# Writing out the tile loop and moving the embedding transposes of a recommendation tower

**Profile.** The page is one execution under the profiler, slowest core; times in us unless marked ns, Lnnn a source line. Parts: engine busy times, 40 slices in busy tenths (PEclk is TensorE's granted clock), DMA queues, the critical chain, the costliest instruction groups (busy, mean ns, idle before and its releaser), DMA issues.

```text
span 616.5 us, 20240 instructions
## 1 busy us (share of the span) xinstructions
PE 535.4 (87%) x7518; PEld 467.5 (76%) x7518; DVE 427.8 (69%) x1105; ACT 440.9 (72%) x1882; POOL 401.5 (65%) x434
## 2 busy tenths in 40 slices
PE   1579788989999988989799889999889899999777
PEld 0466677888887868878688868888688788888576
DVE  4487787787778758787577866777577778777502
ACT  1387778887878848788587867788587878788421
POOL 5777777777777777777777777477674767700040
PEclk9999899999999989999899998999899999999978
DMA  7311514242333314232142423223242423202010
GB/s 221 98 30 27 106 27 86 50 73 60 65 71 56 78 30 87 47 72 62 34 82 48 86 48 66 61 37 75 47 78 46 68 63 59 65 16 59 2 25 1
DMA packets 102308, 37.18 MB, mean 60 GB/s; under 512 B 79680, under 2 KB 95145, under 8 KB 101962
## 3 DMA queue, kind: packets, MB, share of 16 engines
q1 hardware_dynamic: 88019, 21.99, 16.0%
q0 software_dynamic: 13760, 13.84, 12.7%
q10 hardware_dynamic: 440, 0.05, 0.1%
HBM read 27.11 MB, written 8.36 MB: 58 GB/s over the span
## 4 chain that ended last, share of the span: by engine, by line
PE 57%; ACT 22%; DVE 10%; issue 7%; DMA 1%; POOL 1%; ACTq 1%; SPq 0%; DVEq 0%
PE p_y L577 12%; PE p_y L566 12%; PE p_mlp L473 9%; PE p_out L442 9%; ACT y0sq L766 9%; PE p_z L502 6%; DVE emb_lo L887 5%; PE p_mlp L481 3%; DVE y0s L1015 3%; ACT sd_sb L770 2%; ACT h_sb L714 2%; ACT top_in L798 2%; ACT sd_sb L754 2%; DVE r_sb L1012 2%; ACT zt L736 1%
## 5 line engine op out<-in xcount | busy, mean ns | idle before, releaser
L384 POOL DMA_INDIRECT emb<-in_rows,idx_sb x416 | 393.7, 946 | 144.7 <-issue 124.9
L766 ACT ACTIVATE y0sq<-p_y 104x128 f32<-104x128 f32 x512 | 135.0, 285 | 27.4 <-PE p_y L566 22.6
L577 PE MATMUL p_y<-mix_sb,y0s 105*128 105x128 f32 x1024 | 140.4, 281 | 1.3 <-DVE y0s L1015 1.3
L577 PEld LDWEIGHTS p_y<-mix_sb,y0s 105*128 105x128 f32 x1024 | 130.0, 197 | 1.9 <-DVE y0s L1015 1.9
L566 PE MATMUL p_y<-ws_hi,emb_hi 128*104 128x256 f32 x256 | 84.3, 329 | 44.0 <-DVE emb_lo L887 32.0
L766 ACT ACTIVATION_READ_ACCUMULATOR y0sq<-p_y 104x1 f32 x512 | 110.3, 216 | 0.0
L1004 DVE SCALAR_TENSOR_TENSOR nbuf<-p_y,gs_out,r_sb 128x512 f32<-128x512 f32 x128 | 96.2, 752 | 4.5
L736 ACT COPY zt<-p_z 128x136 f32<-128x136 f32 x128 | 51.3, 401 | 58.8 <-PE p_z L502 58.0
L1015 DVE TENSOR_TENSOR y0s<-p_y,r_sb 104x512 f32<-104x512 f32 x128 | 88.5, 692 | 4.4
L473 PE MATMUL p_mlp<-top_in,w_sb 128*128 128x128 f32 x600 | 88.2, 288 | 1.6 <-ACT top_in L798 1.6
L781 ACT ACTIVATE y1sq<-p_y,gs_out 128x512 f32<-128x512 f32 x128 | 87.2, 681 | 1.4 <-PE p_y L577 1.3
(11 more groups left out here) (135 smaller groups left out, 758.3 us busy)
## 6 DMA issues: line engine op xcount, KB each, us to landing
z_pairs<-zt SPq DMA_DIRECT2D x60, 136.0 KB
emb<-in_rows,idx_sb POOLq DMA_INDIRECT x416, 2.5
zs<-z_pairs SPq DMA_DIRECT2D x60, 64.0 KB
dense_x<-in_dense SPq DMA_DIRECT2D x16, 128.0 KB
top_in<-in_dense SPq DMA_DIRECT2D x15, 128.0 KB, 2.1
zs<-z_pairs SPq DMA_DIRECT2D x45, 32.0 KB
wl_raw<-in_wl_pairs SPq DMA_DIRECT2D x1, 1280.0 KB, 6.7
w_sb<-in_w SPq DMA_DIRECT2D x1, 1280.0 KB, 9.7
```

The costliest lines, as they stand in the source:

```text
L384: nc.gpsimd.indirect_dma_start(emb[b][:, i, h, :], None, rows, bass.IndirectOffsetOnAxis(ap=idx[:, b, blk:blk + 1], axis=0),).then_inc(row ...
L577: last = nc.tensor.matmul(p_y1[m][:, g * P:(g + 1) * P], y0s[m][:, g, :], mix_sb[:].rearrange("r j p -> r (j p)"), start=True, stop=True)
L766: last = nc.scalar.activation(y0sq[:, m, g, :], p_y0[m][0:ROWS, g * E:(g + 1) * E], ACT.Square, accum_out=ss[:, m, g:g + 1])
```

**Timings so far.**

| | before |
|---|---|
| median of three executions | 619.79 us |
| profiled execution | 618.45 us |
| its span | 616.5 us |
| PE busy | 535.4 us (87%) |
| PEld busy | 467.5 us (76%) |
| ACT busy | 440.9 us (72%) |
| DVE busy | 427.8 us (69%) |
| POOL busy | 401.5 us (65%) |
| chain that ended last | PE 57%, ACT 22%, DVE 10%, issue 7% |

**Computes.**

```python
e = jnp.stack([tbl_f[ids[:, f]] for f in range(26)], axis=1)       # 2048 x 26 x 64
x = layer_norm(dense_t @ Wd.T, gd, bd)
y = layer_norm(jnp.einsum('bnd,ed->bne', sparse_t, Ws), gs, bs)    # sparse_t is e
y = jnp.einsum('bne,pn->bep', y, Wsi)
y = layer_norm(y, gsi, bsi)
y = jnp.swapaxes(y, 1, 2)
T = jnp.concatenate([x[:, None, :], y], axis=1)
Z = jnp.einsum('bnd,bmd->bnm', T, T)
Zflat = Z[:, TRIL_I, TRIL_J]
out = layer_norm(Zflat @ Wl.T, gl, bl)
...
h = jnp.concatenate([z, r_dense_t], axis=1)
h = jnp.maximum(h @ W_top1 + b_top1, 0.0)
h = jnp.maximum(h @ W_top2 + b_top2, 0.0)
y = h @ W_top3
```

**Modification.** On TensorE, ScalarE and VectorE all tiles are written out. The transposes of a batch go from ahead of Z in an odd step to behind Z in the even step before it; the copy and the subtraction stay in the odd step, but come first there on ScalarE, and behind the nbuf operation and ahead of y0s on VectorE. The pairs product takes two chunks in each of its three steps, where it took three, one and two. Top layer 3 is issued ahead of Z also behind the last tile; there its copy on ScalarE comes ahead of the last Z's copy and DMA issues, VectorE makes `top_in` in ScalarE's place, and the 28 last moves are dealt out 12, 12 and 4 to the queues of GpSimd, SyncE and ScalarE (they were 14, 10 and 4).

```diff
-WL_STEPS = {0: (0, 1, 2), 1: (3,), 2: (4, 5)}
+WL_STEPS = {0: (0, 1), 1: (2, 3), 2: (4, 5)}
...
-LAST_QUEUES = ["pool", "sp", "pool", "act", "sp", "pool", "sp", "pool"]
+LAST_QUEUES = ["pool", "sp", "act", "pool", "sp", "pool", "sp"]
...
-        def walk(engine, pair):
-            pair(0)
-            pair(1)
-            with engine.Fori(2, LAST_PAIR) as it:
+        def walk(pair):
+            for it in range(TILES // 2):
                 pair(it)
-            pair(LAST_PAIR)
...
             def before_z(it, b, k):
 
                 t = tile_no(it, b)
-                if k % 2 == 1 and k < 7 and exists(t):
-                    embed_transposes(t, b, (k + 1) // 2)
-                if k == 7 and exists(t + 1):
-                    embed_transposes(t + 1, 1 - b, 0)
...
-                if k == 1 and exists(t - 3):
-                    top3_matmul(t - 3)
...
             def behind_z(it, b, k):
 
                 t = tile_no(it, b)
+                if k % 2 == 0 and k < 6 and exists(t):
+                    embed_transposes(t, b, k // 2 + 1)
+                if k == 6 and exists(t + 1):
+                    embed_transposes(t + 1, 1 - b, 0)
...
                 if exists(t):
                     before_z(it, b, k)
+                if k == 1 and exists(t - 3):
+                    top3_matmul(t - 3)
                 if is_chunk(s - 2):
                     z_matmul(s - 2, k)
...
             # ScalarE
             def step(it, b, k):
                 t = tile_no(it, b)
                 s = t * CHUNKS + k
+                if k % 2 == 1 and k < 7 and exists(t):
+                    embed_copy(t, (k + 1) // 2)
+                if k == 7 and exists(t + 1):
+                    embed_copy(t + 1, 0)
                 if is_chunk(s - 2):
                     act.wait_ge(v1_ready, at_least(s - 1))
...
-                if k % 2 == 1 and k < 7 and exists(t):
-                    embed_copy(t, (k + 1) // 2)
-                if k == 7 and exists(t + 1):
-                    embed_copy(t + 1, 0)
-
                 if is_chunk(s - 1):
...
+                if k == 1 and is_last(t - 1):
+                    y_copy(t - 3)
                 if is_chunk(s - 2):
                     z_copy(it, b, k)
...
-                if k == 1 and exists(t - 3):
+                if k == 1 and exists(t - 3) and exists(t):
                     y_copy(t - 3)
-                if k == 2 and exists(t - 2):
+                if k == 2 and exists(t - 2) and exists(t):
                     act.wait_ge(z_tp, at_least(t - 1))
...
             # VectorE
+                if k % 2 == 1 and k < 7 and exists(t):
+                    embed_rest(t, (k + 1) // 2)
+                if k == 7 and exists(t + 1):
+                    embed_rest(t + 1, 0)
                 if is_chunk(s):
                     m = k % 2
                     dve.wait_ge(sd0_ready, at_least(s + 1))
...
-                if k % 2 == 1 and k < 7 and exists(t):
-                    embed_rest(t, (k + 1) // 2)
-                if k == 7 and exists(t + 1):
-                    embed_rest(t + 1, 0)
                 if is_chunk(s - 1):
...
+                if k == 2 and is_last(t - 1):
+                    dve.wait_ge(z_tp, LAST)
+                    for kc in range(ZK):
+                        last = nc.vector.tensor_scalar(top_in[:, kc, :], p_mlp[:, kc * P:(kc + 1) * P], c("gl", kc),
+                                                       c("bl", kc), ALU.mult, ALU.add)
+                    last.then_inc(z_t_ready, 1)
```

More of the change, by code:

```diff
@@ L647, in last_tile @@
                 last.then_inc(top3_mm, 1)
-            walk(pe, pair)
+            walk(pair)
             for k in range(CHUNKS):
@@ L840, in last_tile @@
                 y_copy(LAST)
-            walk(act, pair)
+            walk(pair)
             for k in range(CHUNKS):
@@ L1075, in last_tile @@
                                         ALU.add, ALU.max).then_inc(last_h2_dve, 1)
-            walk(dve, pair)
+            walk(pair)
             for k in range(CHUNKS):
```

**Effect.** The kernel now needs 5.6% less time.

The changed kernel takes 585.28 us (median of four executions, 583.63 to 586.36), against 619.62 us of the kernel before in executions beside it. The ratio is 0.9438 with a 95% interval of 0.9397 to 0.9479, so 34 us are gone. The profiled execution took 583.63 us, its span 581.8 us.

A forecast was written before the change was run, and what follows sets the result against it. The prediction took TensorE to bound the steady stretch; terms of 11 + 11.4 + 3 + 3 = 28 us were to bring 619.8 us to about 591 us, with a range of 579 to 606 us.

The forecast's parts named there:

- 11 us (embeddings): Even steps of the steady stretch: reordering transposes, copy and subtraction gains 11 us of y0's 25.3 us wait.
- 11.4 and 3 us (loop): Four loop back edges on TensorE: writing them out gains 11.4 us of waits and 3 us of slower matmuls.
- 3 us (end): Kernel end: putting the copy of y ahead of four DMA issues gains about 3 of 3.40 us TensorE idle.
- TensorE bounds the steady stretch: Steady stretch: TensorE's matmuls are busy for 87% of the span, and what it loses is mostly three waits.
- the four waits of 11.4 us: y0 waits in four places for nothing the profile shows; taken for loop jumps, 11.4 us, gone when written out.
- 3 us for slow matmuls: Matmuls just behind a loop jump run slower for a while; estimated gain 3 us.
- the wait for the low half: y0 in even steps waits for the embeddings' low half, 25.3 us in 36 places; claimed to go, partly gained.
- I take 45% of the 25.3 us, 11 us: Even steps: share of y0's wait counted as gained, since ScalarE hands over later and Z's nbuf wait grows.
- The rival, 645 us: Odd steps: ScalarE sets the pace, adding 65 us against some 40 us removed; slower by over 0.5%, chance 0.05.

**Why the prediction was right in sum and wrong in its parts.**

The main cause of the measured gain is the loop. Written out alone, it takes the kernel from 619.76 to 603.26 us, 16.5 us; put back into the changed kernel it costs 19.5 us, of a change that gained 34.3 us. The four parts, each undone by itself in the changed kernel, cost 19.5 (loop), 7.6 (dealing of the pairs product), 5.3 (end) and 2.4 us (embedding order), together 34.8 us. That this meets the 34.3 us so closely says little, as each figure is known to 2 to 4 us only.

The prediction added 11 us (embeddings), 11.4 and 3 us (loop) and 3 us (end) to 28 us. That the sum came out near the 34.3 us is in part luck: the 8.6 us too much for the embeddings stand against the 7.6 us of the dealing, which was not in it.

That TensorE bounds the steady stretch, and that its waits are what can be gained: right in the main. But neither its busy time nor the sum of its waits was a good measure. Over ten tiles the changed kernel needs 331.26 us and the one with the old embedding order 333.77 us, and yet the busy time of the matmuls is higher in the faster one, 318.64 against 315.17 us; that of the weight loads is 279.56 against 281.02 us. The Trainium skill ("Trainium Kernel Development and Optimization", Performance Expectations) calls matmul busy time a bad metric of how close a kernel is to roofline, because matmuls are pipelined, and the busy share of weight loads a good one; this trace agrees, with the 3.47 us by which the first rose as the time fell. The waits misled in the same way: over these ten tiles the matmuls of the changed kernel wait 6.3 us less than with the old embedding order (12.2 against 18.5 us), and 2.5 us are gained.

That the four waits of 11.4 us are the loop's back edges and go with it: right, and shown by the run with the loop alone written out, where 0.7 us of them is left. The Trainium skill ("Runtime: NRT & Kernel Launch", Instruction fetch mechanics) says that a taken branch to code outside the fetched window stalls the engine until that code is loaded; the trace agrees, with waits of 2.5 to 3.2 us at the back edges of the kernel with the loop put back, and with three or four loads of 16 KB in the profile's instruction queue in the 12 us around each of them, where four stretches of 12 us between them have one or two; which load ends which wait is not shown. The term of the sum, 11.4 us and 3 us for slow matmuls, was too small: 16.5 to 19.5 us were measured. The 3 us were mis-sized; the four long tiles of the kernel before last 4.3 us longer than the others on average (38.2 against 33.9 us), of which 2.9 us are the wait (11.4 us in four), so that some 6 us are left for the matmuls behind the four waits.

That the wait for the low half goes, and that only a part of its 25.3 us is gained, because the copy and the subtraction now hold up nbuf (the normalised y1, which Z needs) and y0s: right in its mechanism, wrong in its size. The step that failed is "I take 45% of the 25.3 us, 11 us". It was worth 2.4 us, within the noise: with transposes, copy and subtraction in their old places the changed kernel takes 587.64 us in place of 585.28 us. ScalarE's squares, its root and VectorE's y0s are on the chain with either order; only the place where TensorE waits for them moved, from y0 to the transposes of zn (the normalised pairs product) and to Z, whose wait for nbuf rose from 6.5 to 16.0 us. A second reason lies in the first tiles: there the chain of the changed kernel runs on the gathers, and with half of the gathers replaced by plain copies it takes 580.88 us, 4.4 us less. Between 30 and 170 us its matmuls wait 3.4 us for gathered rows, those of the kernel with the old order not at all; of a lead of 3.5 us at the third tile's x statistics (64.51 against 67.97 us) 0.5 us is left at the sixth (164.40 against 164.87 us).

That the end gains 3 us: right in kind, mis-sized. The end as it was costs 5.3 us. From the last Z's copy to the first matmul of top layer 1 takes 6.3 us with it and 1.9 us in the changed kernel, so 4.3 us are the shorter path. The 40 matmuls of that layer take 7.56 us with the old end and 4.73 us in the changed kernel, but 7.55 us also with the new end and the loop put back, so this difference is not shown to be the old end's.

What the sum left out is the dealing of the pairs product, which the prediction did not speak of: 7.6 us, as the changed kernel with three, one and two chunks in its steps takes 592.89 us. Over the ten steady tiles 5.5 us of it are seen (336.78 against 331.26 us), and 3.5 us with the old embedding order (337.28 against 333.77 us), so the dealing does not owe its worth to the embeddings. Nine matmuls ahead of Z in an even step delayed ScalarE, which hands over the operands of the next Z and y0, while the odd step behind had too few matmuls to cover that: the chain left TensorE there, and with six and six it stays.

The rival, 645 us with ScalarE setting the pace of all odd steps, did not come: ScalarE sets the pace of some steps of a tile, as it had done before. The chain that ended last ran on ScalarE for 22% of the span before and for 10% after.

**What to carry to other kernels.**

When a wait is ended by a chain of other engines, look where the chain started and where else it ends before counting the wait as a gain: here 25 us of waiting for one operand turned in good part into waits for two others, and 2.4 us were gained. Work that an engine does in order between two hand-overs is worth dealing evenly over the steps; here moving three matmuls by one step gained 7.6 us, more than the new order of the copies. A loop whose back edge leaves the engine without instructions can cost the wait and, behind it, matmuls at the lower clock, here about 4.3 us for a wait of 2.9 us.

**What was not expected of the hardware.**

A back edge leaves TensorE standing for about 3 us (11.4 us in four). In the 12 us around the first one of the kernel with the loop put back the granted clock is 0.86, where it is 1.00 over ten tiles of the changed kernel: from 0.6 us behind the gap, matmuls start 0.21 us apart in place of 0.12 us. The clock does not fall behind every such gap: in that kernel it fell behind waits of 3.17, 2.79 and 2.50 us and stayed up behind one of 2.72 us.

GpSimd needs 1.25 us for the issue of one gather of 128 rows (0.94 us and 0.30 us behind it), whether or not anyone waits for it, so 26 gathers take 32.6 us of the 33.1 us of a tile of the changed kernel. In the run with half of the gathers replaced, a plain copy of as many rows took it 0.60 us and 0.30 us, and a gather and a copy together 1.87 us where two gathers take 2.51 us. The kernel that is left is close to the pace of its gathers, but not held by it in the later tiles: with the lighter gathers these took 33.4 us.
